# A quarter of the first pass's exponentials kept in DRAM for the second pass of an eight-core attention kernel

## What was changed

In the first pass, a quarter of the tiles (the last 2 of a group's 4 heads, the last 4 of 8 row tiles: 8 tiles of 128x1024 in each of 20 groups) have their exponentials written to SBUF in place of PSUM and stored in DRAM (512 KB each, 160 tiles). In the second pass ScalarE and VectorE leave these out, so that a group has 12 steps of two tiles, 480 tiles in all; each kept tile is loaded again, GpSimd scales and rounds it with two operations, and a DMA with transpose brings it to keys on the partitions. The number of value products is as before; the score products go from 1280 to 960. The next queries, which stood in SBUF, go to DRAM too, through one copy in SBUF, and come back in the stage behind. The schedule of the work between the tiles is drawn together to the shorter sequences.

```diff
@@ row_maxima, SyncE, ScalarE
+            def store_kept(n):
+                for left, (_, _, i) in enumerate(rows):
+                    if i is not None:
+                        s = KEPT * n + i
+                        sp.wait_ge(exped, T * n + left + 1)
+                        sp.dma_start(kept_dram[s], homes[s % KB][0]).then_inc(kept_stored[s % KB], 16)
...
                 load_heads(sp, qs[n % 2], ks[n % 2], parts, b, g, loaded[n % 2])
+                if n:
+                    store_kept(n - 1)
...
+                    if i is not None:
+                        s = KEPT * group + i
+                        dst, rounded_chunks = homes[s % KB]
+                        if s < KB:
+                            act.wait_ge(chunk_made, rounded_chunks)
+                        else:
+                            act.wait_ge(kept_stored[s % KB], 16 * (s // KB))
...
@@ shift_rows, VectorE
+            for h in range(RH):
+                dve.reciprocal(kept_scale[:, :, h], kept_sums[:, :, FIRST_RH + h, FIRST_RT:TB]).then_inc(scaled, 1)
...
@@ attend
-    U = 2 * TB
+    U = TB + TB // 2
...
+            def integers(j):
+                n, i = divmod(j, KEPT)
+                h, t = divmod(i, RT)
+                e = back[:, j % BB, :]
+                if j >= BB:
+                    pool.wait_ge(back_loaded[j % BB], 16 * (j // BB))
+                pool.tensor_scalar(e, e, kept_scale[:, n, h, t:t + 1], MAGIC, ALU.mult, ALU.add).then_inc(scaled, 1)
+                pool.wait_ge(scaled, j + 1)
+                if j >= 2:
+                    pool.wait_ge(row_turned[j % 2], 16 * (j // 2))
+                pool.tensor_scalar(int_rows[:, j % 2, :], e, -MAGIC, 1.0, ALU.add, ALU.mult).then_inc(integral, 1)
...
+            def turn_row(j):
+                n, i = divmod(j, KEPT)
+                h, t = divmod(i, RT)
+                sp.wait_ge(integral, j + 1)
+                if n >= 2 and i == 0:
+
+                    sp.wait_ge(used, U * (n - 1))
+                sp.dma_start_transpose(turned_kept[:, n % 2, h, :, t * P:(t + 1) * P], int_rows[:, j % 2, :]
+                                       ).then_inc(row_turned[j % 2], 16)
+                if j + BB < NJ:
+                    sp.dma_start(back[:, j % BB, :], kept_dram[j + BB]).then_inc(back_loaded[j % BB], 16)
...
-                    h = 2 * p + a
+                    h, kt, qh = (2 * p + a, u, 0) if u < TB else (a, 2 * (u - TB) + p, 1)
...
+                if u == TB:
+                    for j in range(2):
+                        pe.wait_ge(row_turned[j], 16 * (KEPT * (n + 1) // 2))
...
+                            weights = (wq[:, (2 * step + p) % 6, h * 512:(h + 1) * 512] if h < FIRST_RH
+                                       else turned_kept[:, n % 2, h - FIRST_RH, kt, :])
```

More of the change, by code:

```diff
@@ L906, in key_stacks, with kept_place, group_rows, kept_out @@
     return [[arena.sb([P, GH, S], BF16) for j in range(2)] for _ in range(2)]
+RH, RT = 2, TB // 2
+KEPT = RH * RT
+FIRST_RH, FIRST_RT = GH - RH, TB - RT
+def kept_place(i):
+    return FIRST_RH + i // RT, FIRST_RT + i % RT
+def group_rows():
+    kept = [(*kept_place(i), i) for i in range(KEPT)]
+    plain = [(h, t, None) for h in range(GH) for t in range(TB) if (h, t) not in [k[0:2] for k in kept]]
+    every = len(plain) // len(kept)
+    rows = []
+    for i, k in enumerate(kept):
+        rows += plain[every * i:every * (i + 1)] + [k]
+    return rows
+def kept_out(nc):
+    flat = nc.arena[:, 0:QKC * B * S].rearrange("p (c t) -> p c t", c=QKC)
+    return [(flat[:, c, 0:S], CHUNK_ORDER.index(c)) for c in (2, 3, 4)]
+def kept_in(nc):
+    arena = Arena(nc.arena, 2 * B * S)
+    turned = arena.sb([P, 2, RH, TB, RT * P], BF16)
+    rows = arena.sb([P, 2, S], BF16)
+    back = arena.sb([P, 3, S])
+    return turned, rows, back
 VALUES_AHEAD, VALUES_EVERY = 12, 16
@@ L951, in row_maxima, with row_at @@
     jobs = [(b, c) for b in range(B) for c in CHUNK_ORDER][1:]
+    rows = group_rows()
+    homes = kept_out(nc)
+    KB = len(homes)
+    kept_stored = [st.sem(f"m_kept{j}") for j in range(KB)]
+    back_loaded = st.sem("m_back")
+    def row_at(m):
+        n, left = divmod(m, T)
+        h, t, i = rows[left]
+        return n, h, t, i, (n * GH + h) * TB + t
     def round_chunk(eng, b, c, out, left, done, base):
@@ L1002, in _ @@
                 load_heads(sp, q_stack, k_stack, parts, 0, n, ahead)
+            back = kept_in(nc)[2]
+            for i in range(back.shape[1]):
+                sp.wait_ge(kept_stored[i % KB], 16)
+                sp.dma_start(back[:, i, :], kept_dram[i]).then_inc(back_loaded, 16)
+            store_kept(NG - 1)
+            for j in range(KB):
+                sp.wait_ge(kept_stored[j], 16 * ((NG * KEPT + KB - 1 - j) // KB))
             sp.wait_ge(ahead, 16 * 4)
+            sp.wait_ge(back_loaded, 16 * back.shape[1])
         @block.tensor
@@ L1016, in rows_of @@
             def rows_of(m, q):
[L1017 to L1018 removed]
+                n, h, t, _, _ = row_at(m)
+                if m % T == 0:
                     pe.wait_ge(loaded[n % 2], 16 * 2 * (n // 2 + 1))
[L1020 removed]
                 for c in range(2):
@@ L1230, in x_of, with out_at, stat_at, root_at @@
         return nc.own_x if b == 0 else later_x
-    def due(step, first, gap=STEPS * NT):
-        for b in range(B):
[L1235 to L1249, removed]
+    def out_at(b, t):
+        return OUT + (3 * t if b == LAST else 5 * t // 2)
+    def stat_at(b, t):
+        return out_at(b, t) + (4 if b == LAST else 6)
+    def root_at(b, r):
+        return stat_at(b, HALF * r + HALF - 1) + 1
+    def turn_at(b, t):
+        return root_at(b, 0) + NEWTON + 3 + 6 * t if b == LAST else OUT + 21 + 5 * t
+    def query_at(b, t):
+        return turn_at(b, t) + (7 if b == LAST else 2)
+    def queried_at(b, t):
+        return query_at(b, t) + (6 if b == LAST else 2)
+    END = queried_at(LAST, TB - 1) + 3
+    def timetable(at):
+        table = {}
+        for b in range(B):
+            for t in range(TB):
+                table.setdefault(STEPS * (b + 1) + at(b, t), []).append((b, t))
+        return table
+    def due(step, table):
+        return table.get(step, ())
+    outs, adds, biases, stat_times = (timetable(at) for at in (
+        out_at, lambda b, t: out_at(b, t) + 2, lambda b, t: out_at(b, t) + 3, stat_at))
+    turns, norms, affines = (timetable(at) for at in (
+        turn_at, lambda b, t: turn_at(b, t) - 2, lambda b, t: turn_at(b, t) + 1))
+    queries_at = [timetable(lambda b, t: query_at(b, t) + (m if b == LAST else (m + 1) // 2)) for m in range(3)]
+    largest_at, q_stores = timetable(queried_at), timetable(lambda b, t: queried_at(b, t) + 1)
+    JOB_LEAD = 6
+    def jobs_at(step):
+        out = []
+        for n in range(NG):
+            for i in range(KEPT):
+                if max(U * n - JOB_LEAD + 3 * i // 2, i // 2) == step:
+                    out.append(KEPT * n + i)
+        return out
+    def store_at(n):
+        b = n // GB
+        return max(U * (n + 1), STEPS * b + out_at(b - 1, TB - 1) + 2 if b else 0)
     with nc.Block() as block:
@@ L1280, in _ @@
                     gather(n + 1)
-                if tile := due(step, OUT + 3, OUT_GAP):
+                for tile in due(step, biases):
+                    if tile == (0, 0):
+                        pool.wait_ge(w_loaded, all_w)
                     bias(*tile)
+                for j in jobs_at(step):
+                    integers(j)
         @block.sync
@@ L1314, in _ @@
             load_cols(sp, shift, A["L1_ln2_b"], w_loaded)
[L1315 to L1318, removed]
+            for step in range(STEPS * B + END):
+                n, u = divmod(step, U)
+                if u == 0 and 1 <= n and n + 1 < NG:
+                    load(n + 1)
+                for group in range(NG):
+                    if store_at(group) == step:
+                        store(group)
+                for b in range(1, B):
+                    if STEPS * (b + 1) + 2 == step:
+                        load_x(b)
+                for j in jobs_at(step):
+                    turn_row(j)
+                for tile in due(step, q_stores):
+                    store_q(*tile)
+            sp.wait_ge(q_stored, 16 * NT)
         @block.tensor
@@ L1338, in product @@
                 n, u = divmod(step, U)
-                qh, kt = divmod(u, TB)
                 if u == 0:
                     pe.wait_ge(gathered, n + 1)
-                if kt == 0 and step:
-                    pe.wait_ge(copied, 2 * n + qh)
+                if u in (0, TB) and step:
+                    pe.wait_ge(copied, 2 * n + u // TB)
                 pe.wait_ge(rounded, 2 * step + 2)
[L1346 to L1349, removed]
+                if u == TB:
+                    for j in range(2):
+                        pe.wait_ge(row_turned[j], 16 * (KEPT * (n + 1) // 2))
+                if u < TB:
+                    for h in range(GH):
```

(68 more changed lines are left out.)

83 lines of the change are left out of this document (51 added, 32 removed).

## What the kernel has to compute

```python
def fq_zero(x, bits=W_BITS):
    levels = 2.0 ** bits - 1.0
    delta = jnp.maximum(jnp.max(x), 1e-08) / levels
    q = jnp.clip(jnp.round(x / delta), 0.0, levels) * delta
    return x + jax.lax.stop_gradient(q - x)

def attention(x, ctx, Wq, Wk, Wv, Wo, bo, heads):
    ...
    scores = jnp.einsum('bhnd,bhmd->bhnm', q, k) * dh ** (-0.5)
    w = jax.nn.softmax(scores, axis=-1)
    w = fq_zero(w)
    out = jnp.einsum('bhnm,bhmd->bhnd', w, v)
    out = out.transpose(0, 2, 1, 3).reshape(b, n, c)
    return out @ Wo + bo
```

## The kernel as it stood

| what | value |
|---|---|
| time, median of 3 runs | 2554.65 us (2554.07 to 2554.76) |
| span of the profiled execution, slowest core | 2552.4 us |
| first pass: TensorE, VectorE, ScalarE, GpSimd busy in 500 to 600 us | 59.72, 97.48, 99.03, 19.39 us |
| second pass: the same in 1400 to 1500 us | 90.59, 92.49, 95.41, 10.83 us |
| second pass: first exponential begins, last rounding begins | 1123.5 us, 1734.1 us |
| share of the DMA engines' time in 1400 to 1500 us | 0.32 |
| granted TensorE clock in 1400 to 1500 us | 1.00 |

### Its profile

How to read it: one execution, slowest core, us unless ns; L and a number is a source line. 1 busy time by engine, 2 the same in 40 slices (tenths; PEclk the granted TensorE clock), 3 DMA queues, 4 the chain that set the end, 5 groups by cost and what they waited for, 6 DMA issues and landing times. The chain is left out here.

```text
span 2552.4 us, 26233 instructions; the slowest of 8 cores (2541.1 to 2552.4 us)
## 1 busy us (share of the span) xinstructions
PE 1874.2 (73%) x8460; PEld 759.3 (30%) x8460; DVE 1868.3 (73%) x2667; ACT 1737.3 (68%) x2635; POOL 440.4 (17%) x490
## 2 busy tenths in 40 slices
PE   7889776566665555548889989897336996896696
PEld 4544321111111001111134333345103355323344
DVE  3873379999999999957789998996685112783515
ACT  2225369999999899969999999992683203364202
POOL 1221041211211205000010100101682002211001
PEclk9999998999899999979999999998557998998898
DMA  6102021210211220212212322210206001413000
GB/s 163 41 21 103 8 66 29 54 35 19 54 35 19 54 41 13 37 25 34 43 33 39 58 39 54 36 22 25 82 17 190 1 0 54 77 32 104 16 0 11
DMA packets 58670, 113.96 MB, mean 45 GB/s; under 512 B 11371, under 2 KB 43179, under 8 KB 53515
## 3 DMA queue, kind: packets, MB, share of 16 engines
q1 hardware_dynamic: 57735, 111.47, 19.2%
q10 hardware_dynamic: 800, 0.82, 0.1%
HBM read 78.22 MB, written 26.12 MB: 41 GB/s over the span
## 5 line engine op out<-in xcount | busy, mean ns | idle before, releaser
L1054 DVE TENSOR_REDUCE s1r_ntops<-s1m_ps_rows 128x1 f32<-128x1024 f32 x640 | 726.0, 1211 | 16.9 <-PE s1m_ps_rows L1022 16.9
L1075 ACT ACTIVATE s1m_ps_rows<-s1m_ps_rows,s1r_ntops 128x1024 f32<-128x1024 f32 x640 | 696.4, 1088 | 18.7 <-DVE s1r_ntops L1054 18.7
L1022 PE MATMUL s1m_ps_rows<-s1m_mks,s1m_mqs 128*128 128x512 bf16 x1280 | 396.2, 398 | 299.4 <-ACT s1m_ps_rows L1075 293.4
L1422 ACT ACTIVATE s1a_w<-s1a_ps_keys 128x1024 f32<-128x1024 f32 x640 | 593.6, 1123 | 21.2 <-PE s1a_ps_keys L1333 14.9
L1437 DVE TENSOR_SCALAR s1a_wq<-s1a_w 128x1024 bf16<-128x1024 f32 x640 | 435.9, 706 | 73.8 <-ACT s1a_w L1422 71.6
L1333 PE MATMUL s1a_ps_keys<-s_arena 128*128 128x512 bf16 x1280 | 373.9, 384 | 35.1 <-ACT s1a_w L1422 23.4
L1022 PEld LDWEIGHTS s1m_ps_rows<-s1m_mks,s1m_mqs 128*128 128x128 bf16 x1280 | 77.4, 98 | 619.7 <-ACT s1m_ps_rows L1075 598.9
L1347 PE MATMUL s1a_ps_z<-s1a_wq,s1a_vs 128*32 128x512 bf16 x1280 | 127.6, 389 | 33.5 <-DVE s1a_zs L1443 19.4
L1333 PEld LDWEIGHTS s1a_ps_keys<-s_arena 128*128 128x128 bf16 x1280 | 90.8, 98 | 193.9 <-ACT s1a_w L1422 117.4
L1075 ACT ACTIVATION_READ_ACCUMULATOR s1m_ps_rows<-s1m_ps_rows,s1r_ntops 128x1 f32 x640 | 123.3, 193 | 0.0
L2792 DVE TENSOR_REDUCE s2a_halves<-s2a_ps_m 128x1 f32<-128x512 f32 x160 | 99.4, 682 | 31.6 <-PE s2a_ps_m L2654 31.0
(11 more groups left out here) (333 smaller groups left out, 2853.4 us busy)
## 6 DMA issues: line engine op xcount, KB each, us to landing
s_arena<-ints SPq DMA_DIRECT2D x40, 384.0 KB, 13.7
ints<-s1m_stage SPq DMA_DIRECT2D x12, 768.0 KB, 8.1
s1m_mqs<-ints SPq DMA_DIRECT2D x20, 384.0 KB, 5.4
s1m_mks<-ints SPq DMA_DIRECT2D x20, 384.0 KB, 7.0
s1x_X<-in_x_dram SPq DMA_DIRECT2D x4, 1280.0 KB, 18.2
x<-s1x_X SPq DMA_DIRECT2D x4, 1280.0 KB, 10.2
s_arena<-s1a_zs SPq DMA_DIRECT2D x80, 64.0 KB, 5.5
exps<-k1s_e SPq DMA_DIRECT2D x8, 640.0 KB, 3.0
```

What stands on the lines that cost most here:

```text
L1022: last = nc.tensor.matmul(ps[:, q % RING, c * 512:(c + 1) * 512], qs[n % 2][:, h, t * P:(t + 1) * P], ks[n % 2][:, h, c * 512:(c + 1) * 51 ...
L1054: dve.tensor_reduce(ntops[:, m:m + 1], ps[:, place[m] % RING, :], AX_X, ALU.max, negate=True).then_inc(topped, 1)
L1075: act.activation(ps[:, q % RING, :], ps[:, q % RING, :], ACT.Exp, bias=ntops[:, n:n + 1], accum_out=sums[:, n:n + 1]).then_inc(exped, 1)
L1422: act.activation(w[:, n % 4, :], ps_s[:, n % SB, :], ACT.Exp).then_inc(exped, 1)
```

## Measured

The kernel now needs 4.5% more time.

| kernel | median | ratio to before, 95% interval |
|---|---|---|
| before | 2554.7 us | |
| changed | 2670.72 us (lowest 2666.83) | 1.0453 (1.0436 to 1.0471) |

The changed kernel is 4.5% slower. In some executions of these kernels the cores of a die, or of both, show a lower granted clock and the time is some per cent longer; the medians given contain such executions, which moves none by more than 3 us (2668.5 for the changed kernel without them), and the profiled cores are on dies without it. The profiled executions are 2552.4 us (before, core 0) and 2671.2 us (after, core 6), 118.8 us apart. From the start of the second pass's first exponential to the start of its last rounding it is 610.6 us before (1123.5 to 1734.1) and 704.8 us after. The cores of one execution differ in this stretch, by up to 12 us (695.6 to 704.8 in the changed kernel).

The account below looks back on a forecast made before the run. VectorE, blocked by GpSimd, was to pace the second pass at about 715 us, about 105 more than now; with perhaps 5 us for stores and queries, and a little off for overlap, 2650 us, range 2585 to 2730.

Parts of the forecast that it names:

- That ScalarE bounded the pass and that a quarter of its work goes: Second pass: ScalarE's 640 exponentials, 593.6 us, set the time before; the change takes away 160 of them, 149 us.
- That GpSimd and VectorE take turns: Second pass: GpSimd's new operations block VectorE's SBUF-to-SBUF roundings; about 0.6 to 0.7 us lost beside an addition in the trace.
- That each operation takes 1 us from VectorE: Second pass: each new GpSimd operation costs VectorE about 1 us, 16 a group, less some 4 us while it reads PSUM.
- That nothing else would bind: Second pass: GpSimd's 358 us would fit beside ScalarE's 445 us; the kept tiles' loads and transposes got no time.
- the total for the pass, 715 us: Second pass: about 37 us for 15 groups and 32 for the first five, about 105 us more than the present 610.
- That the rest adds about 5 us: Outside the second pass: first pass bound as before; stores and the queries' way through DRAM add perhaps 5 us.
- The forecast's way to a faster kernel: Second pass: engines hardly hinder each other, about 24 us a group, kernel about 2430 us; chance of faster 0.15.

## Review

### Why the prediction was right in direction and size, and where its sum was wrong

**The outcome.** The kernel went from 2554.7 to 2670.7 us (1.0453, 1.0436 to 1.0471); 2650 was forecast, 2585 to 2730. 94.2 of the 118.8 us between the two profiles are in the second attention pass, which grew from 610.6 to 704.8 us although it computes a quarter fewer exponentials.

**The main cause.** GpSimd's two operations for each kept tile and VectorE's roundings hinder each other, and the transfers of the kept tiles make TensorE and VectorE wait; together the two cost more than twice what the dropped exponentials gave. Runs in which one or both were nearly taken away show it for the second pass:

| second pass, us | kept tiles' transfers whole | nearly none |
|---|---|---|
| GpSimd's operations whole | 704.8 | 658.1 |
| GpSimd's operations narrow (32 of 1024 columns) | 635.8 | 533.8 |

The kernel before takes 610.6. So leaving out the 160 exponentials and roundings gave 77 us (610.6 - 533.8), and doing their work elsewhere cost 171 (704.8 - 533.8). Of these, GpSimd's operations alone cost 124 and the transfers alone 102; they overlap, so that with the other in place each is worth 69 and 47. Three of the numbers are of the slowest core and 533.8 is of core 0; core 0 alone has 695.6, 657.4, 630.8 and 533.8, the same picture. "Nearly none" leaves the first two of the twenty groups their whole transfers, and "narrow" leaves GpSimd short operations, so the costs are rather larger than these differences.

A lower clock of TensorE goes with both costs (granted 0.86 on average over 520 us of the pass, where it was 1.00). No run separates it. As an estimate from the score products' mean, 422 ns in place of 384, the 960 of them hold TensorE 36 us longer, and TensorE was busy for 366 of 520 us; what part of the 94 us that is stays open.

**That ScalarE bounded the pass and that a quarter of its work goes.** Right as to what bounded it: ScalarE was busy for 504 of 520 us before. Its 149 us were not given back in full even with both costs nearly gone: the pass then took 533.8 us, 77 less. Some 24 of the missing us are in the first two groups, which still had whole transfers: they took 38.8 and 29.1 us, the next three, at ScalarE's pace, 22.0 to 22.4. The last fifteen took 26.6 each. What holds those fifteen was not tried; ScalarE waited 75.2 us for score products in the pass, and VectorE 23.6 us for the store of the queries.

**That GpSimd and VectorE take turns.** Right, and this is the step that gave the forecast its direction. It was read from a VectorE operation on four numbers that took 0.85 us beside a GpSimd addition. With 320 unused operations of the same form put into the kernel before, and nothing else, the kernel took 2688.7 us, 1.0523 (1.0507 to 1.0538) of before, and the mean rounding went from 706 to 994 ns; with the operations made narrow in the changed kernel it was back at 716. The Trainium skill, in "SBUF — State Buffer", section "SBUF: two separate sides", says that GpSimd and a VectorE operation in a two-port mode share a port pair by an exclusive lock held for the whole instruction, so that one fully blocks. The trace agrees where both engines have work without a break: there roundings of 0.68, 1.53 and 1.52 us alternate with GpSimd operations of 1.95 and 1.36. That the rounding is an operation in such a mode no run shows.

**That each operation takes 1 us from VectorE.** This term was mis-sized. The forecast took 1 us for each and let a quarter of that go where VectorE reads PSUM, 12 us a group or 0.75 us for each operation. It had no row for the full microsecond: of the two GpSimd additions that it read, one of 0.86 us cost VectorE about 0.7 (0.85 us for an operation that otherwise takes 0.17) and one of 1.24 us about 0.6. With the 320 unused operations VectorE was busy for 725.1 us of the pass where it had been for 544.0, 0.57 us for each operation, of which the roundings have 0.52 (589.8 us for 627 of them against 428.1 for 629). Some 44 us of this fell into time in which VectorE had been idle (66.6 us before, 22.2 after), and so the kernel lost 134 us, 0.42 for each. Without a break of work on either side the loss is 0.78 us: two GpSimd operations and three roundings then take 3.49 us. The mean is lower: 171 of the 640 roundings met no such operation, and VectorE's operations on PSUM were not longer beside one (its scaled copies out of PSUM 737 ns against 741). GpSimd paid as well: its two operations went from 1.12 and 1.04 us to 1.77 and 1.36.

**That nothing else would bind.** This step failed. The forecast gave the kept tiles' loads and transposes no term in the second pass. The DMA engines' share went from 0.24 to 1.00 over 520 us of the pass, at 222 GB/s where it had been 40. The waits show how that reached the compute engines. TensorE waits 46.9 us for turned tiles, nearly all of it in the first five groups, with the next scores behind it; 19.1 of these are in the very first, whose eight tiles GpSimd starts only 9 us after the pass has begun. VectorE waits 43.7 us to empty its one buffer of queries, whose store is in the same queue (19.6 with the transfers nearly gone, 80.8 with GpSimd's operations narrow and the transfers whole). GpSimd waits 64.7 us until a turned tile frees its buffer. With the transfers nearly gone the kernel took 2627.9 us, with plain DMAs in place of the transposing ones 2650.8, with tiny loads alone 2636 to 2638.

**So the total for the pass, 715 us against 704.8 measured, was near in part by luck:** too much for GpSimd's interference was made up by nothing for the transfers. The sum had 32 us for each of the first five groups and 37 for the others; they took 33.8 (the first alone 43.0) and 35.7. But it made VectorE the full engine, and VectorE was busy for 419 of 520 us.

**That the rest adds about 5 us.** Short: the pass began 4.9 us later and the part behind it took 19.7 us more. Two places hold 18 of these: the first exponential of the stage that rounds the queries comes 9.2 us later after the pass's last rounding, behind the store of the queries and their way back, and that stage takes 94.8 in place of 85.9 us, with 8.8 us of waits for loads in it. That the round trip is the whole cause of these was not tried.

**The forecast's way to a faster kernel,** that the two engines hardly hinder each other and the pass takes 24 us a group, needed both costs away. With both nearly gone the groups took 22.0 to 22.4 us without a norm beside them and 26.6 with one.

### What to carry to other kernels

Before work is moved to an engine that looks idle, find in the trace an instruction of it beside the busiest engine's own form and read both durations: two engines that are busy for 17% and 73% of the span can still not run side by side. Then price the transfers by the DMA engines' share as well as by bytes, and ask which waits stand behind them in the same queue and in TensorE's order, and what the first group has to wait for before the pipeline is full. A forecast total that comes out right is not a proof of its terms: one kernel with the suspected operations alone, on unused data, sizes the term by itself.

### What the runs showed of the hardware that was not expected

- A GpSimd operation of 1.04 to 1.12 us took 0.78 us from VectorE where both had work without a break (two such operations and three roundings every 3.49 us) and 0.57 us on average over the pass, while GpSimd's own two went to 1.77 and 1.36 us. In the changed kernel 256 of the 480 roundings took under 0.7 us and 99 took 1.5 us or more.
- The transposing DMA is dear in engine time. With plain transfers of the same 256 KB the share in 1400 to 1500 us was 0.82 at 243 GB/s, against 1.02 at 235 GB/s, and the median time from issue to landing was 3.1 us against 4.3. The Trainium skill, "Advanced Engine Details and Errata", section "X-Bar Transpose (TRN2)", has such DMAs as fast as regular ones; for this form, 128x1024 of two bytes from SBUF to SBUF in blocks of 128 columns, the trace does not agree.
- The granted clock of TensorE in the pass was 1.00 (2.4 GHz) before and averaged 0.86 in the changed kernel, with parts at the lower level, and 0.97 with both costs nearly gone: where TensorE waited more, busy for 366 us of 520 in place of 461, it was granted less. A score product took 422 ns on average in place of 384. How much of the pass that is worth was not measured by itself.
